# A two-layer block on eight cores: one batch's expert sums and half of a key-value product move to ScalarE and GpSimd, the residual stays in place, and the steps are reordered

**Profile.** One profiled execution on the slowest core, in us unless ns is written; L12 is line 12 of the kernel. 1 busy time (PEld: TensorE's weight loads), 2 busy tenths in 40 slices (PEclk: granted clock), 3 DMA queues, 4 the chain that ended last, 5 costly groups with the idle time before them and its releaser, 6 DMA issues.

```text
span 339.7 us, 5319 instructions; the slowest of 8 cores (329.0 to 339.7 us)
## 1 busy us (share of the span) xinstructions
PE 287.6 (85%) x1844; PEld 211.6 (62%) x1844; DVE 229.7 (68%) x597; ACT 173.7 (51%) x262; POOL 114.0 (34%) x340
## 2 busy tenths in 40 slices
PE   0861975976699979998987998679999999999995
PEld 0541543733445868765664875438789767888884
DVE  2179668789669877998569879926786582265222
ACT  2375485247428653527865464621756747524331
POOL 7706454108635801055516802821121003220000
PEclk9985598979879979999999999976999999999999
DMA  7999400000000000000000000000000000000000
GB/s 160 295 340 342 144 33 0 0 3 1 2 0 1 2 0 0 3 2 0 2 0 31 3 2 2 0 2 0 0 1 33 2 0 2 0 2 31 1 3 31
DMA packets 5965, 12.52 MB, mean 37 GB/s; under 512 B 1265, under 2 KB 4785, under 8 KB 5426
## 3 DMA queue, kind: packets, MB, share of 16 engines
q1 hardware_dynamic: 5938, 12.18, 11.5%
HBM read 11.13 MB, written 1.05 MB: 36 GB/s over the span
## 4 chain that ended last, share of the span: by engine, by line
PE 59%; DVE 17%; POOL 11%; issue 6%; ACT 5%; DMA 1%; DVEq 0%; POOLq 0%; ACTq 0%
PE ps L902 16%; PE ps L893 14%; PE ps L703 4%; PE ps L792 4%; DVE q_pad L1435 3%; PE ps L726 3%; PE ps L685 2%; PE ps L794 2%; PE ps L770 2%; PE ps L828 2%; PE ps L835 2%; PE ps L816 2%; PE ps L735 2%; POOL st L526 2%; POOL st L527 1%
## 5 line engine op out<-in xcount | busy, mean ns | idle before, releaser
L902 PE MATMUL ps<-moe_sb,relu_sb 128*128 128x256 f32 x288 | 71.0, 392 | 0.0
L893 PE MATMUL ps<-y_t,moe_sb 128*128 128x256 f32 x288 | 69.9, 388 | 0.0
L902 PEld LDWEIGHTS ps<-moe_sb,relu_sb 128*128 128x128 f32 x288 | 55.5, 196 | 8.8 <-issue 0.7
L893 PEld LDWEIGHTS ps<-y_t,moe_sb 128*128 128x128 f32 x288 | 54.8, 194 | 8.0 <-issue 0.4
L1512 DVE SCALAR_TENSOR_TENSOR xacc<-ps,gate,xacc 128x256 f32<-128x256 f32 x64 | 27.9, 477 | 31.0 <-PE ps L902 30.6
L1044 ACT ACTIVATE relu_sb<-ps 128x512 f32<-128x512 f32 x36 | 21.4, 595 | 53.5 <-PE ps L893 53.5
L1170 POOL TENSOR_SCALAR_AFFINE_SELECT probs<-probs 128x256 f32<-128x256 f32 (+1 forms) x48 | 24.7, 528 | 37.6 <-ACT probs L934 36.2
L1435 DVE TENSOR_REDUCE q_pad<-ps 128x2 f16<-128x512 f32 (+1 forms) x48 | 29.8, 690 | 4.7 <-PE ps L685 4.7
L934 ACT ACTIVATE probs<-ps 128x512 f32<-128x512 f32 x48 | 25.2, 603 | 6.8 <-PE ps L685 6.8
L934 ACT ACTIVATE q_t<-ps 128x1024 f16<-128x1024 f16 x16 | 16.1, 1022 | 15.3 <-PE ps L726 15.3
L1046 ACT ACTIVATE relu_sb<-relu_sb 128x512 f32<-128x512 f32 x36 | 22.7, 631 | 1.2
(11 more groups left out here) (181 smaller groups left out, 530.2 us busy)
## 6 DMA issues: line engine op xcount, KB each, us to landing
moe_sb<-in_moe_t SPq DMA_DIRECT2D x2, 2304.0 KB, 18.2
probs<-in_w_t SPq DMA_DIRECT2D x2, 1024.0 KB, 10.2
x_all<-in_x SPq DMA_DIRECT2D x4, 256.0 KB, 10.4
ctx_all<-in_ctx_in SPq DMA_DIRECT2D x4, 256.0 KB, 6.1
out_x<-xacc SPq DMA_DIRECT2D x4, 256.0 KB, 2.2
wkv_sb<-in_wkv_t SPq DMA_DIRECT2D x1, 512.0 KB
b_sb<-in_b SPq DMA_DIRECT2D x1, 512.0 KB, 10.4
dft_sb<-in_dft SPq DMA_DIRECT2D x1, 256.0 KB, 4.8
```

Source lines behind the costliest of these rows:

```text
L893: last = mm(up_ps[:, m * S:(m + 1) * S], moe1_sb[:, c, at + m * 128:at + (m + 1) * 128], y_t[:, c, u % BUFS, :], start=c == 0, stop=c == 1)
L902: last = mm(down_ps[:, t * 256:(t + 1) * 256], relu_sb[:, g % HIDDEN_BUFFERS, m, t * 128:(t + 1) * 128], moe2_sb[:, m, at:at + 256], start ...
```

**Starting point.**

| what | value |
|---|---|
| time, median of 3 | 345.32 us (338.71 to 345.51) |
| profiled execution | 341.48 us, span of its slowest core (core 3) 339.7 us |
| busy: TensorE, VectorE, ScalarE, GpSimd | 287.6, 229.7, 173.7, 114.0 us |
| TensorE busy in 240 to 280, 280 to 300 us | 39.83 of 40, 20.00 of 20 us |
| spin matmuls (L652) | 34, 0.415 us each |
| chain that ended last: TensorE, VectorE, GpSimd | 59%, 17%, 11% |
| mean granted TensorE clock, core 3 | 0.927 |

**Task.**

```python
def hamilton(a, b):                       # product of quaternions, 64 of them in 256 columns
    w = aw * bw - ax * bx - ay * by - az * bz
    x = aw * bx + ax * bw + ay * bz - az * by
    y = aw * by - ax * bz + ay * bw + az * bx
    z = aw * bz + ax * by - ay * bx + az * bw
    return jnp.concatenate([w, x, y, z], axis=-1)
...
Qf, Kf, Vf = (jnp.fft.fft(t, axis=-2) for t in (Q, K, V))       # 256 rows, complex
attended = jnp.fft.ifft(hamilton(hamilton(Qf * filt, Kf * filt), Vf * filt), axis=-2).real
...
# _L1_ffn_ref: 8 experts, the best 2 of each token, and one shared expert
hidden = jnp.square(jax.nn.relu(jnp.einsum('nd,ehd->neh', xf, w1)))
expert_out = jnp.einsum('neh,edh->ned', hidden, w2)
moe_out = jnp.einsum('ned,ne->nd', expert_out, we).reshape(Bx, Tx, Dx)
sh = jnp.square(jax.nn.relu(jnp.einsum('btd,hd->bth', x, cfc)))
return moe_out + jnp.einsum('bth,dh->btd', sh, cproj)
...
x = x + jnp.tanh(g_xattn[0]) * _L0_xattn_ref(_layernorm(x), ctx_1024, ...)   # steps a and k, then f
x = x + jnp.tanh(g_ffn[0]) * _L0_ffn_ref(_layernorm(x), ...)                 # steps f, 8-bit and ternary
x = x + jnp.tanh(g_xattn[1]) * _L1_xattn_ref(_layernorm(x), ctx_1024, ctx_1024)   # steps b, 16 heads
x = x + jnp.tanh(g_ffn[1]) * _L1_ffn_ref(_layernorm(x), ...)                 # steps e
```

**Patch.**

- The results of batch 0's experts are scaled by the gate on ScalarE into one of two buffers, `gated`, and added to the sum on GpSimd. Those of batches 1 to 3 stay on VectorE.
- The imaginary half of the key-value product (`kv_im`) runs on GpSimd, with products of its own, `prod_im`; the real half stays on VectorE. The products with the queries are ordered so that those with the real half come first.
- The residual is kept in `x_all` throughout. `xw_all` and `xacc` go, and with them the copy between the two on GpSimd, one for each batch.
- ORDER is another list: its steps stand in another order, and it has 11 spins where it had 17.

```diff
 ORDER = """
-a0 stats sig
-w1 spin64
+a0 stats
+w1 spin66
+a0 sig
 p0 ident
-a0 keys ctx
+a0 keys
 p0 small
+a0 ctx
+w1 spin89
 a0 proj_kv logistic0 logistic1 logistic2 query dft
 k0 kv_mat kv_re kv_im
+a0 proj_q
+w1 spin65
 p0 sums
-a0 proj_q nyquist
-p0 wsum
-f0 q_mat ham0 ham1 ham2 ham3 spectrum
-p0 round0 round1 clip0 clip1
-f0 inverse
-p0 ternary0
-a1 stats keys
+w1 spin59
+a0 nyquist
+f0 q_mat ham0 ham1
+p0 wsum round0 round1
+f0 ham2 ham3 spectrum inverse
+p0 clip0
+a1 stats
+p0 clip1 ternary0
+a1 keys
+f0 x1 centre int1
 p0 ternary1
-f0 x1 centre int1
+w1 spin42
 a1 ctx sig
 f0 int1_T ffn1_0 gelu0
-a1 proj_kv logistic0 logistic1
-f0 amax0 ffn1_1
-a1 logistic2
-f0 gelu1
+a1 proj_kv
+f0 amax0 ffn1_1 gelu1
+a1 logistic0 logistic1 logistic2 query dft
 k1 kv_mat
-a1 query
-f0 amax1 int2_cols int2
-w1 spin59
-a1 dft
-k1 kv_re
-f0 int2_T ffn2
-w1 spin2
+f0 amax1
+w1 spin44 spin24
+f0 int2_cols int2
+k1 kv_re kv_im
+f0 int2_T
+w1 spin16
+f0 ffn2
 b0 qstats qpad
-w1 spin50 spin55
 a1 proj_q
-w1 spin41 spin12
 b0 query_T0
-w1 spin89
-k1 kv_im
-b0 query_T1 max0 max1 max2
 a1 nyquist
-f1 q_mat ham0
-b0 max3 shift0 max4 exp0
-w1 spin65
-b0 max5 exp1 exp2
-w1 spin42 spin16
-b0 shift1
-w1 spin4
-b0 exp3 mix0 exp4 exp5
-f1 ham1 ham2 ham3 spectrum inverse
+f1 q_mat
+b0 query_T1 max0 max1 max2 max3
 a2 stats
+b0 shift0 max4 exp0 max5 exp1
+f1 ham0
+b0 exp2 shift1 exp3
+f1 ham1 ham2 ham3 spectrum
+b0 mix0 exp4 exp5
+f1 inverse x1 centre
 b0 mix1
-f1 x1 centre
-w1 spin44 spin66 spin19
+w1 spin50
 a2 keys
 f1 int1
 b0 heads
 f1 int1_T
+w1 spin64
 a2 ctx
 f1 ffn1_0
+b0 y
 a2 sig
 f1 gelu0
 a2 proj_kv
-b0 y moe
 f1 amax0 ffn1_1
+b0 moe
+f1 gelu1
+w1 spin19
 k2 kv_mat
-f1 gelu1
-w1 spin24
-a2 logistic0
 f1 amax1
-w1 spin31
-a2 logistic1
-e0 up0 up1
-a2 logistic2
+e0 up0
+b0 logits
+e0 up1
+a2 logistic0 logistic1
+f1 int2_cols int2
+a2 logistic2 query
 k2 kv_re
-f1 int2_cols
-a2 query
-b0 logits
-f1 int2
-e0 rank down0 gates up2
+e0 rank down0
 f1 int2_T
 a2 dft
 f1 ffn2
+b1 qstats
 a2 proj_q
-b1 qstats
+e0 gates up2
+b1 qpad
+f2 q_mat
...
-        xw_all = sb("xw_all", [P, BUFS, TILES, D])
-        xacc = sb("xacc", [P, BUFS, TILES, D])
...
+        prod_im = sb("prod_im", [P, 2, 2, 4, NQ])[:]
...
+        gated = sb("gated", [P, 2, TILES, D])
...
-        def key_value_step(eng, it, name, steps):
-
-
-            link = Link(eng, steps, 6 * it)
+        def key_value_matrices(eng, it, link):
+
+            A.wait_drained(eng, it, ("proj_kv", 0))
+            A.wait_drained(eng, it, ("proj_kv", 1))
+            if it:
+
+                eng.wait_ge(s_kv_im, it)
+            link(quaternion_matrices(eng, mat_kv, raw_kv))
+
+        def key_value_part(eng, it, part, terms, link):
+
             key, value = mat_kv[:, :, 0], mat_kv[:, :, 1]
-            if name == "kv_mat":
-                A.wait_drained(eng, it, ("proj_kv", 0))
-                A.wait_drained(eng, it, ("proj_kv", 1))
-                link(quaternion_matrices(eng, mat_kv, raw_kv))
-                return
-            part = 0 if name == "kv_re" else 1
-            link.k = 1 if part == 0 else 4
-            products(eng, prod_kv[:, 0], key[:, 0], value[:, part])
-            link(products(eng, prod_kv[:, 1], key[:, 1], value[:, 1 - part]))
-            link(eng.tensor_tensor(prod_kv[:, 0], prod_kv[:, 0], prod_kv[:, 1], ALU.subtract if part == 0 else ALU.add))
-            if it and part == 0:
+            products(eng, terms[:, 0], key[:, 0], value[:, part])
+            link(products(eng, terms[:, 1], key[:, 1], value[:, 1 - part]))
+            link(eng.tensor_tensor(terms[:, 0], terms[:, 0], terms[:, 1], ALU.subtract if part == 0 else ALU.add))
+            if it:
 
                 eng.wait_ge(s_ham, it)
-            k0, k1, o = prod_kv[:, 0, 0], prod_kv[:, 0, 1], key_value[:, part]
+            k0, k1, o = terms[:, 0, 0], terms[:, 0, 1], key_value[:, part]
             eng.tensor_tensor(o[:, 1:4:2], k0[:, 1:3], k1[:, 0:4:3], ALU.add)
             eng.tensor_tensor(o[:, 0], k0[:, 0], k1[:, 1], ALU.subtract)
-            last = eng.tensor_tensor(o[:, 2], k1[:, 2], k0[:, 3], ALU.subtract)
-            if part == 0:
-                link(last)
-            else:
-                last.then_inc(s_kv, 1)
+            eng.tensor_tensor(o[:, 2], k1[:, 2], k0[:, 3], ALU.subtract).then_inc(s_kv_re if part == 0 else s_kv_im, 1)
...
-                sp.wait_ge(s_acc, ROUND * (u + 1))
-                sp.dma_start(out_v[:, TILES * u:TILES * (u + 1), :], xacc[:, u % BUFS]).then_inc(s_stored[u % BUFS], 16)
+                sp.wait_ge(s_acc[u], ROUND)
+                sp.dma_start(out_v[:, TILES * u:TILES * (u + 1), :], x_all[:, u]).then_inc(s_stored[u % BUFS], 16)
...
-                    pe.wait_ge(s_relu if key[0] == "up" else s_acc, it * ROUND + key[1] + 1)
+                    if key[0] == "up":
+                        pe.wait_ge(s_relu, it * ROUND + key[1] + 1)
+                    else:
+                        pe.wait_ge(s_acc[it] if it else s_gated, key[1] + 1)
...
+            def gate_result(k):
+
+                if k == 1:
+                    act.wait_ge(s_gates, 1)
+                if k >= 2:
+                    act.wait_ge(s_acc[0], k - 1)
+                act.wait_ge(s_down, k + 1)
+                ps, e = banks[BANK["e", 0, ("down", k)]], EXPERTS[k]
+                for t in range(TILES):
+                    w = gate[:, 0, t, e:e + 1] if e < E else tgain[:, 3:4]
+                    last = nc.scalar.activation(gated[:, k % 2, t, :], ps[:, t * 256:(t + 1) * 256], ACT.Copy, scale=w)
+                last.then_inc(s_gated, 1)
+
             def expert(u, kind, k):
+                if kind == "down" and u == 0:
+                    gate_result(k)
...
-                    if it >= BUFS:
-                        pool.wait_ge(s_stored[it % BUFS], 16 * (it // BUFS))
-                    g.tensor_scalar(xacc[:, it % BUFS], xw_all[:, it % BUFS], 1.0, None, ALU.mult).then_inc(s_base, 1)
-
-            def expert(it, kind, k):
-                pass
-
-            run(lambda name: None, stage_a, stage_f, stage_b, expert)
+            def expert(u, kind, k):
+                if kind == "down" and u == 0:
+                    pool.wait_ge(s_gated, k + 1)
+                    if k:
+                        pool.wait_ge(s_acc[0], k)
+                    else:
+                        pool.wait_ge(s_y, 1)
+                    g.tensor_tensor(x_all[:, 0], x_all[:, 0], gated[:, k % 2], ALU.add).then_inc(s_acc[0], 1)
+
+            def stage_k(it, name):
+                if name == "kv_im":
+                    pool.wait_ge(s_kv_steps, 3 * it + 1)
+                    key_value_part(g, it, 1, prod_im, Link(g, s_kv_im_steps, 2 * it))
+
+            run(lambda name: None, stage_a, stage_f, stage_b, expert, stage_k)
...
-                    for kind, l_part, r_part in ((0, 0, 0), (1, 1, 1)) if piece == 0 else ((2, 0, 1), (3, 1, 0)):
+                    for kind, l_part, r_part in ((0, 0, 0), (3, 1, 0)) if piece == 0 else ((1, 1, 1), (2, 0, 1)):
...
+                    if name == "ham0":
+                        dve.wait_ge(s_kv_re, it + 1)
+                    if name == "ham1":
+                        dve.wait_ge(s_kv_im, it + 1)
...
-                    xw = xw_all[:, it % BUFS]
+                    xw = x_all[:, it]
                     dve.wait_ge(s_const_late, 16 * N_LATE)
-                    if it >= BUFS:
-
-                        dve.wait_ge(s_base, it - BUFS + 1)
...
-                if k == 0:
-                    dve.wait_ge(s_base, u + 1)
-                else:
-                    dve.wait_ge(s_acc, g)
+                if u == 0:
+                    return
+                if k:
+                    dve.wait_ge(s_acc[u], k)
                 dve.wait_ge(s_down, g + 1)
                 down_ps = banks[BANK["e", u, ("down", k)]]
                 for n in range(2):
                     w = gate[:, u % BUFS, n, e:e + 1] if e < E else tgain[:, 3:4]
-                    sums = xacc[:, u % BUFS, n, :]
+                    sums = x_all[:, u, n, :]
                     last = v.scalar_tensor_tensor(sums, down_ps[:, n * 256:(n + 1) * 256], w, sums, ALU.mult, ALU.add)
-                last.then_inc(s_acc, 1)
+                last.then_inc(s_acc[u], 1)
...
-                key_value_step(v, it, name, s_kv_steps)
+                link = Link(dve, s_kv_steps, 3 * it)
+                if name == "kv_mat":
+                    key_value_matrices(v, it, link)
+                elif name == "kv_re":
+                    link.k = 1
+                    key_value_part(v, it, 0, prod_kv, link)
```

More of the change, by code:

```diff
@@ L162 @@
 f1 ffn2
+b1 qstats
 a2 proj_q
-b1 qstats
+e0 gates up2
+b1 qpad
+f2 q_mat
 k2 kv_im
[L166 to L172, removed]
+e0 down1 up3 down2
+f2 ham0 ham1 ham2
 b1 query_T0
+e0 up4 down3
+b1 query_T1 max0 max1 max2 max3
+a2 nyquist
+a3 stats
 e0 up5
-b1 query_T1 max0 max1 max2
-f2 ham2
-a2 nyquist
+b1 shift0
+e0 down4
 f2 ham3 spectrum
-e0 down4
-b1 max3 shift0 max4
+b1 max4 exp0 max5 exp1
```

(87 more changed lines are left out.)

**Effect.** Change in run time: +2.2%.

| | before | after |
|---|---|---|
| time, median of 4 | 343.37 us (338.71 to 345.51) | 346.59 us (344.52 to 348.79) |
| profiled execution | 341.48 us, slowest core 339.7 | 348.79 us, slowest core 347.0 |
| busy: TensorE, VectorE, ScalarE, GpSimd | 287.6, 229.7, 173.7, 114.0 us | 296.5, 224.9, 180.2, 143.3 us |
| TensorE busy, mean of the 8 cores | 283.3 us | 286.8 us |
| VectorE busy, mean of the 8 cores | 229.5 us | 225.7 us |

The changed kernel takes 1.022 times as long as the kernel before, with a 95% interval from 1.013 to 1.032. It became slower, by some 4 to 11 us; whether by more than 2% stays open.

The account below looks back on a forecast made before the run. After the first 40 us TensorE was taken to bound the kernel. Less idle (6 us) plus fewer spins (3) minus GpSimd's longer passes (2) gave 7 us off 341.5: 334 us, range 326 to 342 us.

Parts of the forecast that it names:

- 18 us leave VectorE: Batch 0's 18 gated accumulations (8.6 us) and the imaginary half in the three later batches (9.3 us) leave VectorE.
- A third of that becomes less TensorE idle: In the middle stretches, where VectorE's short chains hold TensorE up, a third of some 18 us shortens TensorE's idle: 6 us.
- Six spins fewer give 3 us: Twelve matmuls of 0.415 us leave TensorE, 5 us; 3 counted, since part only becomes idle or a lower granted clock.
- The prices of single passes: Estimates: a first-batch result through ScalarE and a GpSimd addition about 2.4 us, not 1; the imaginary half on GpSimd about 6.
- gives back 2 us: GpSimd's longer passes, in one order with masks, Nyquist products and logistic steps, cost 2 us of the gain.
- The rival that was named, with 348 us: GpSimd's passes delay masks and column scales, four times 2 to 3 us; clock falls mid-kernel. Slower by over 2%: 0.12.

**Why the prediction was wrong.**

**What was forecast.** 334 us, 7 us less than the profiled 341.5, by: 18 us leave VectorE, of which a third shortens TensorE's idle (6 us); six spins fewer (3 us); GpSimd's longer passes give back 2 us. The new list was taken as neutral without a word. Measured: a median of 346.59 us where the kernel before has 343.37, and a ratio of 1.022 (1.013 to 1.032) of like executions. Core median means below: the median span of the cores whose mean granted clock was at least 0.91. It rose from 334.2 to 340.75 us, by 6.6.

**The main cause is the new list of steps, in its part up to about 160 us.** At the inverse transform of batch 2 the kernel before stands at 149.0 us and the changed kernel at 159.4, 10.4 us behind; with the old list put back and everything else as in the change it stands at 152.8, so 6.6 of the 10.4 us are the list's. With all work left on VectorE and only the list (and the residual) changed, it stands at 161.2, and the core median is 345.1 us: 10.9 us more than before, more than the whole change costs. In that kernel the list puts VectorE's imaginary half (2.7 us) ahead of the norm that leads to the query transposes instead of into the wait for them, and joins the products with the queries into one block of 4.25 us in front of the inverse, where 2.49 us stood. TensorE's wait at the query transposes grew from 2.46 us, or 3.3 us with the spins in front of it, to 7.05. In the changed kernel, where the half isn't on VectorE, it is 4.62 us, and TensorE has a second wait of 2.6 to 4.8 us shortly before it, for scalings that VectorE does beside GpSimd's half. No step of the forecast priced this: its sum had terms for work that moved between engines and none for steps that moved in time.

**What the list gives later.** From the inverse of batch 2 to the end the changed kernel needs 183.8 us, the kernel before 186.3, and the old list with both moves 190.5. So the list fits the gated sums, and that is why the old list put back whole did not help at the end (core median 342.85 us). The effects of list and moves don't add, and neither alone is the cause of the whole: list alone +10.9 us, both moves in the old list +8.7, all together +6.6, each with the residual in place.

**18 us leave VectorE: this step failed.** Its busy time, in the mean of the cores, fell by 3.8 us (229.5 to 225.7), and by 3.0 of them already with the new list and the residual in place and no work moved (226.5). So the moves took 0.8 us off it, with 21 us of work gone. With the gated sums moved alone, 8.6 us by their rate before, it was 224.9 us, 1.6 less. With the half moved as well, 12.4 us, it was 225.7, not less, and the core median was 340.75 us in both. While GpSimd works, it stretches VectorE's operations that run beside it: in batch 0, VectorE's four products for the real half took 3.03 us instead of 1.43, and GpSimd's own took 3.57 us beside them where they took 2.77 beside small operations. The Trainium skill, SBUF — State Buffer, section "Who interferes with whom", states that VectorE and GpSimd share one pair of ports as an exclusive lock, taken by a VectorE operation with two inputs in SBUF against a GpSimd operation that reads SBUF, and by `tensor_scalar` in its two-port modes. The traces agree for two inputs: a `tensor_tensor` of two elements for each partition took 0.67 us beside GpSimd's products of 0.69 us, instead of 0.16, and the reciprocal, with one input, took 0.15 us as before. `tensor_scalar` stretched as well (0.65 us instead of 0.17 to 0.23); its mode no trace shows.

**A third of that becomes less TensorE idle: failed with it.** In the new list the moves gave 4.3 us, and the gated sums moved alone gave as much (345.1 to 340.75 us in the core median). In the old list they cost 8.7 us. Gated sums on two engines are a chain of one more hop, and ScalarE takes its work in the list's order: in the old list the gating, waiting for an expert's matmuls, held the padded keys behind it, and TensorE idled for 2.88 us at the key transposes instead of 1.64.

**Six spins fewer give 3 us: this step failed, though not for want of spins.** On the cores with a granted clock of at least 0.91 TensorE was busy for 283.7 us, before for 283.3, with twelve matmuls (5 us) fewer: the lower granted clock took them back. It was 0.67 to 0.77 between 60 and 80 us, where the kernel before had 0.88 to 0.96. TensorE was busy for 10.6 to 12.8 us of these 20, before for 15.1 to 16.2. Yet ten spins put back there, which raised that clock to 0.83 to 0.90, made the kernel no faster: ratio 1.023 against 1.022, core median 343.9 us against 340.75. Paying for the clock in spins cost more than it gave.

**The prices of single passes were right.** A gated result takes 0.84 us on ScalarE and 1.36 on GpSimd, 2.2 us where 2.4 were put down; the half takes GpSimd 6.0 us (in the mean of the four batches four products 3.05, a sum 1.35, three small ones 1.6 together) where 6 were put down. What was wrong with "gives back 2 us" is where it gives back: not in front of the masks, for which TensorE waited at most 1.0 us in all on any core, where it had waited up to 2.1, but on VectorE's own operations. The rival that was named, with 348 us, came near the time; its fall of the clock was seen, but its collision with masks and scales was not what the runs showed, so that its number came near is luck in that part.

**What stays open.** How the list's 10.9 us divide between idle time and the lower clock was not separated, nor which of its displaced steps costs how much: it was put back only whole. The times at the inverse transforms come from one profiled execution of each kernel. The core medians of three placements rest on only 17 to 20 cores, so differences of 1 to 2 us between them are not to be leaned on. Whether the half alone gains in the new list is open for that reason. No run has the old list and the residual in place alone; that the residual is free rests on the first 160 us of a run with the list alone.

**What to carry to other kernels.**

When a change comes with a new order of steps, price the order as a term of its own: for each wait of the bounding engine, look which independent work of the helper stands in it now and whether it still stands there afterwards. Before counting work that moves from VectorE to GpSimd as saved, ask what VectorE runs beside it: here 12.4 us of work left and VectorE's busy time did not fall (224.9 and 225.7 us). An order is tuned to one placement of the work, so list and placement must be measured in all four combinations; either half alone misleads.

**What was not expected of the hardware.**

- A VectorE operation on 128x2 elements took 0.65 us beside GpSimd's elementwise products, instead of 0.16 to 0.23; a reciprocal of the same size took 0.15 us, as before.
- Larger ones stretch as well: four products of 128x256 took 3.03 us instead of 1.43 on VectorE with GpSimd's four beside them, and in the kernel with the old list and both moves one sum of 128x512 took 2.32 us, beside one of GpSimd's gated additions, where before it takes 0.7 to 0.9:

```profile
L1298 DVE TENSOR_TENSOR prod_sb<-prod_sb 128x512 f32<-128x512 f32 x1 | 2.3, 2324 | 0.0
```

- A few microseconds less of TensorE busy time go with a much lower granted clock: between 60 and 80 us 0.67 to 0.77 on all 8 cores with 10.6 to 12.8 us of busy time, where the kernel before had 0.88 to 0.96 with 15.1 to 16.2 us. Full speed being 2.4 GHz, such a stretch is spent in part at its lower level, 1.2 GHz.
